# DLRM tower on one core: the last two table products in two halves of the batch, unused matmuls at the start, transposes and third layers moved

### What does this kernel compute?

```python
e = jnp.stack([tbl_f[ids[:, f]] for f in range(26)], axis=1)       # (512, 26, 128), f32
combined = jnp.concatenate([dense[:, None, :], e], axis=1)         # (512, 27, 128)
gram = jnp.einsum('bfd,bgd->bfg', combined, combined)
z = jnp.concatenate([dense, gram[:, iu, ju], dense], axis=1)       # 128 + 351 + 128
h = relu(z @ W_top1 + b_top1)                                      # 607 -> 512
h = relu(h @ W_top2 + b_top2)                                      # 512 -> 256
y = h @ W_top3                                                     # 256 -> 1
```

### Which lines change?

The last two tables (10 and 11 in the order of `ONEHOT`) are multiplied by `half_product`, first for samples 0 to 255 into `gram`, ahead of pairs(0), then for samples 256 to 511 into the two banks of `layer`, behind pairs(0). Each half matmul has 256 columns. ACT copies each half of both tables at once (`copy_halves`), and the pairs of tiles 2 and 3 and the first layer of tile 0 wait for the second copy. `first_layer` can be called for some of its four blocks, and its waits are for the tile before's relus and, for tiles 1 and 2, its copied y, instead of the copied y alone. The third layer of tile 2 writes to a bank of `turned`. Transposes of tiles 2 and 3 and three of the third layers stand at other places. PE first runs 12 f32 matmuls on a block of zeros that DVE sets. The three tables of 1,250 rows move from the end to places 1 to 3, with ACT's share of chunks. The ids come from a DRAM array that the host has already spread over 128 rows. In all, 12 f32 matmuls are added and 32 matmuls of 512 columns become 64 of 256.

```diff
-ONEHOT = SMALL + MEDIUM[:3]
+ONEHOT = SMALL[:1] + MEDIUM[:3] + SMALL[1:]
...
-ACT_CHUNKS = [2, 2, 1, 2, 2, 1, 2, 2, 1, 3, 2, 2]
+ACT_CHUNKS = [2, 2, 3, 2, 2, 1, 2, 2, 1, 2, 2, 1]
...
+WHOLE = K - 2
+HALF_BATCH = BATCH // 2
+DUMMIES = 12
...
-        layer = [psum(f"layer_{i}", [P, 4, P]) for i in range(2)]
+        layer = psum("layer", [P, 2, 512])
...
-            return layer[n % 2][:, n // 2, :]
+            return layer[:, n % 2, (n // 2) * P:(n // 2 + 1) * P]
...
-        layer3_out = layer[0][0:1, 3, :]
+            return layer[:, m, 2 * P:3 * P]
+
+        def layer3_out(t):
+
+            return layer[0:1, 1, 3 * P:4 * P] if t != 2 else turned[0][0:1, 0, :]
...
-                ids = ids_onehot[first:end, :].unsqueeze(0).to_broadcast([P, end - first, BATCH])
-                sp.dma_start(ids_bc[:, first:end, :], ids).then_inc(ids_bc_loaded[g], 16)
+                sp.dma_start(ids_bc[:, first:end, :], ids_onehot[:, first:end, :]).then_inc(ids_bc_loaded[g], 16)
...
+            def half_product(i, half):
+
+                lo, hi = i % LO_BUFFERS, i % HI_BUFFERS
+                part = slice(half * HALF_BATCH, (half + 1) * HALF_BATCH)
+                if half == 0:
+                    pe.wait_ge(product_copied, (i - PRODUCT_BANKS) // 2 + 1)
+                    pe.wait_ge(hi_done, i + len(FIRST_PIECES))
+                    out = gram[:, i % PRODUCT_BANKS, 0:HALF_BATCH]
+                else:
+                    out = layer[:, i - WHOLE, 0:HALF_BATCH]
+                for c in range(CHUNKS[i]):
+                    place = (FIRST_CHUNK[i] + c) % RING
+                    if half == 0:
+                        if c < DVE_CHUNKS[i]:
+                            pe.wait_ge(dve_onehot, FIRST_DVE[i] + c + 1)
+                        else:
+                            pe.wait_ge(act_onehot, FIRST_ACT[i] + c - DVE_CHUNKS[i] + 1)
+                    pe.matmul(out, table_hi[:, hi, c, :], onehot[:, place, part],
+                              start=(c == 0), stop=False)
+                    if half == 0 and c % LO_CHUNKS == 0:
+                        pe.wait_ge(lo_done, FIRST_LO[i] + c // LO_CHUNKS + 1)
+                    last = pe.matmul(out, table_lo[:, lo, c, :], onehot[:, place, part],
+                                     start=False, stop=(c == CHUNKS[i] - 1))
+                last.then_inc(half_made, 1)
...
-                    pe.wait_ge(product_copied, (K + 1) // 2)
+                    pe.wait_ge(product_copied, WHOLE // 2 + 1)
                 else:
+                    pe.wait_ge(product_copied, WHOLE // 2 + 1 + t // 2)
                     pe.wait_ge(z_merged, 4 * t)
...
-            def first_layer(t):
+            def first_layer(t, ns=range(NT_1)):
                 pe.wait_ge(z_merged, 4 * (t + 1))
                 if t == 0:
                     pe.wait_ge(z_dense, 16 * len(DENSE_STRIPS))
                     pe.wait_ge(w1_summed, W1_PIECES)
-                else:
-                    pe.wait_ge(y_copied, t)
-                for n in range(NT_1):
+                    pe.wait_ge(product_copied, WHOLE // 2 + 2)
+                if t:
+                    pe.wait_ge(h2_act, t)
+                for n in ns:
+                    if n == 1 and t:
+                        pe.wait_ge(h2_dve, t)
+                    if n == 1 and t in (1, 2):
+                        pe.wait_ge(y_copied, t)
...
-                    last = pe.matmul(layer3_out, w3_sb[:, m:m + 1], h2[:, m, :],
+                    last = pe.matmul(layer3_out(t), w3_sb[:, m:m + 1], h2[:, m, :],
                                      start=(m == 0), stop=(m == NT_2 - 1))
                 last.then_inc(y_done, 1)
+
+            pe.wait_ge(dummy_set, 1)
+            for _ in range(DUMMIES):
+                pe.matmul(layer1_out(0), h1[:, 0, :], h1[:, 0, :], start=True, stop=True)
...
             product(9)
-            product(10)
-            product(11)
+            half_product(10, 0)
+            half_product(11, 0)
             transposes(1, [2, 3])
             pairs(0)
+            half_product(10, 1)
+            half_product(11, 1)
             transposes(2, [0, 1])
             pairs(1)
+            transposes(2, [2])
             first_layer(0)
+            transposes(2, [3])
             second_layer(0)
-            transposes(2, [2, 3])
+            pairs(2)
+            transposes(3, [0])
             third_layer(0)
-            pairs(2)
             first_layer(1)
+            transposes(3, [1])
             second_layer(1)
-            transposes(3, [0, 1])
-            third_layer(1)
             transposes(3, [2, 3])
             pairs(3)
+            third_layer(1)
             first_layer(2)
             second_layer(2)
+            first_layer(3, [0])
             third_layer(2)
-            first_layer(3)
+            first_layer(3, [1, 2, 3])
             second_layer(3)
             third_layer(3)
...
-            act.dma_start(ids_bc[:, 0, :], ids_onehot[0:1, :].to_broadcast([P, BATCH])).then_inc(ids_bc_loaded[0], 16)
+            act.dma_start(ids_bc[:, 0, :], ids_onehot[:, 0, :]).then_inc(ids_bc_loaded[0], 16)
...
+            def copy_halves(half):
+                act.wait_ge(half_made, 2 * (half + 1))
+                bank = WHOLE % PRODUCT_BANKS
+                both = (gram[:, bank:bank + 2, 0:HALF_BATCH], layer[:, :, 0:HALF_BATCH])[half]
+                act.activation(slots(half * HALF_BATCH, HALF_BATCH, WHOLE, 2), both.rearrange("p k s -> p s k"),
+                               ACT.Copy).then_inc(product_copied, 1)
...
             copy_turned(1, [1])
+            make_onehot(11)
             copy_products(8)
-            make_onehot(11)
-            copy_products(10)
+            copy_halves(0)
             copy_turned(1, [2, 3])
             act.wait_ge(params_loaded, 16)
             act.wait_ge(w1_summed, W1_PIECES)
-            copy_columns(0, 0)
-            copy_columns(0, 1)
-            copy_columns(0, 2)
-            copy_columns(0, 3)
+            for j in range(4):
+                copy_columns(0, j)
+            copy_halves(1)
             copy_turned(2, [0, 1])
...
             copy_columns(1, 3)
+            copy_turned(2, [2, 3])
             relu_2(0)
-            copy_turned(2, [2, 3])
+            copy_columns(2, 0)
             copy_y(0)
-            copy_columns(2, 0)
             relu_1(1, 0)
             copy_columns(2, 1)
             relu_1(1, 2)
             copy_columns(2, 2)
             copy_columns(2, 3)
+            copy_turned(3, [0, 1])
             relu_2(1)
-            copy_turned(3, [0, 1])
-            copy_y(1)
             copy_turned(3, [2, 3])
             copy_columns(3, 0)
+            copy_y(1)
             relu_1(2, 0)
             copy_columns(3, 1)
             relu_1(2, 2)
             copy_columns(3, 2)
             copy_columns(3, 3)
             relu_2(2)
+            relu_1(3, 0)
             copy_y(2)
-            relu_1(3, 0)
             relu_1(3, 2)
             relu_2(3)
             copy_y(3)
...
+            dve.memset(h1[:, 0, :], 0.0).then_inc(dummy_set, 1)
...
-        feed("ids_onehot_dram", low_halves(ids[sample][:, ONEHOT].T)),
+        feed("ids_onehot_dram", np.broadcast_to(low_halves(ids[sample][:, ONEHOT].T), (P, K, BATCH))),
```

More of the change, by code:

```diff
@@ L207, in tower @@
         product_copied = sem("product_copied")
+        half_made = sem("half_made")
+        dummy_set = sem("dummy_set")
         rows_landed = [[sem(f"rows_{t}_{g}") for g in range(len(GROUPS))] for t in range(TILES)]
@@ L243, in layer1_out @@
         def layer1_out(n):
-            return layer[n % 2][:, n // 2, :]
+            return layer[:, n % 2, (n // 2) * P:(n // 2 + 1) * P]
         def layer2_out(m):
-            return layer[m][:, 2, :]
-        layer3_out = layer[0][0:1, 3, :]
+            return layer[:, m, 2 * P:3 * P]
+        def layer3_out(t):
+            return layer[0:1, 1, 3 * P:4 * P] if t != 2 else turned[0][0:1, 0, :]
         block = ctx.enter_context(nc.Block())
@@ L502, in copy_products @@
             def copy_products(i):
-                count = min(2, K - i)
-                act.wait_ge(chunk_used, FIRST_CHUNK[i + count])
-                both = gram[:, i % PRODUCT_BANKS:i % PRODUCT_BANKS + count, :].rearrange("p k s -> p s k")
-                act.activation(slots(0, BATCH, i, count), both, ACT.Copy).then_inc(product_copied, 1)
+                act.wait_ge(chunk_used, FIRST_CHUNK[i + 2])
+                both = gram[:, i % PRODUCT_BANKS:i % PRODUCT_BANKS + 2, :].rearrange("p k s -> p s k")
+                act.activation(slots(0, BATCH, i, 2), both, ACT.Copy).then_inc(product_copied, 1)
+            def copy_halves(half):
[4 more added lines that the diff above has]
+                               ACT.Copy).then_inc(product_copied, 1)
             def copy_turned(t, groups):
@@ L532, in copy_y @@
                 act.wait_ge(y_done, t + 1)
-                act.activation(y_row[0:1, t * P:(t + 1) * P], layer3_out, ACT.Copy).then_inc(y_copied, 1)
```

(1 more changed line is left out.)

### What did one profiled run look like?

How to read it: one execution, slowest core, us unless ns; L and a number is a source line. 1 busy time by engine, 2 the same in 40 slices (tenths; PEclk the granted TensorE clock), 3 DMA queues, 4 the chain that set the end, 5 groups by cost and what they waited for, 6 DMA issues and landing times.

```text
span 118.1 us, 2555 instructions
## 1 busy us (share of the span) xinstructions
PE 98.6 (83%) x984; PEld 86.6 (73%) x984; DVE 77.5 (66%) x214; ACT 75.5 (64%) x162; POOL 66.4 (56%) x60
## 2 busy tenths in 40 slices
PE   0059999999999999999989029998899859993992
PEld 0057788888888888888879029997799849992990
DVE  5889999999999999999500860088108810386111
ACT  2398969999999899993062950288128850682120
POOL 0777777878877877777877777776710000000000
PEclk9999999999999999999999855999999999999999
DMA  2899999679999911111155121221210000000000
GB/s 75 214 386 394 386 391 356 189 221 311 149 309 310 375 40 44 47 39 44 36 96 98 46 67 44 54 65 44 60 35 6 0 0 3 6 0 0 0 6 1
DMA packets 6445, 14.60 MB, mean 124 GB/s; under 512 B 1946, under 2 KB 2754, under 8 KB 6413
## 3 DMA queue, kind: packets, MB, share of 16 engines
q1 hardware_dynamic: 4208, 10.59, 27.5%
q0 software_dynamic: 1792, 3.67, 11.1%
q10 hardware_dynamic: 432, 0.18, 1.0%
HBM read 14.43 MB, written 0.00 MB: 122 GB/s over the span
## 4 chain that ended last, share of the span: by engine, by line
PE 73%; DVE 11%; ACT 7%; DMA 4%; issue 2%; SPq 1%; DVEq 0%; ACTq 0%
PE gram L348 21%; PE gram L352 21%; PE gram L382 15%; PE layer L400 11%; DVE z L655 10%; DMA table_raw<-tbl_dram 4%; ACT z L520 3%; PE turned L367 3%; PE layer L420 2%; PE layer L412 2%; DVE h L665 1%; ACT h L525 1%; ACT feats L506 1%; ACT feats L513 1%; SPq L258 1%
## 5 line engine op out<-in xcount | busy, mean ns | idle before, releaser
L321 POOL DMA_INDIRECT rows<-tbl_dram,ids_sb x56 | 66.2, 1181 | 19.4 <-issue 16.2
L348 PE MATMUL gram<-onehot,table_hi 128*128 128x512 f32 x102 | 41.9, 411 | 7.1 <-ACT table_hi L472 7.1
L352 PE MATMUL gram<-onehot,table_lo 128*128 128x512 f32 x102 | 41.2, 404 | 0.0
L655 DVE COPY_PREDICATED z<-mask_sb,gram 27x128 f32<-27x128 int32 (+1 forms) x64 | 17.8, 278 | 29.1 <-ACT z L520 28.2
L620 DVE TENSOR_SCALAR onehot<-ids_bc,const_sb 128x512 fp32r<-128x512 int16 x80 | 35.7, 472 | 0.6 <-DMA const_sb<-consts_dram 0.6
L348 PEld LDWEIGHTS gram<-onehot,table_hi 128*128 128x128 f32 x102 | 20.1, 197 | 11.3 <-ACT table_hi L472 7.1
L520 ACT ACTIVATE z<-gram 27x128 f32<-27x128 f32 (+1 forms) x64 | 16.3, 255 | 18.1 <-PE gram L382 17.2
L352 PEld LDWEIGHTS gram<-onehot,table_lo 128*128 128x128 f32 x102 | 20.1, 197 | 4.1
L382 PE MATMUL gram<-feats 128*64 128x54 f32 x512 | 17.5, 235 | 6.3 <-DVE z L655 5.1
L382 PEld LDWEIGHTS gram<-feats 128*64 128x64 f32 x512 | 17.1, 150 | 7.1 <-ACT feats L513 6.2
L626 DVE TENSOR_TENSOR table_lo<-table_raw,table_hi 128x256 fp32r<-128x256 f32 x51 | 20.7, 406 | 0.0
(11 more groups left out here) (20 smaller groups left out, 24.8 us busy)
## 6 DMA issues: line engine op xcount, KB each, us to landing
table_raw<-tbl_dram SPq DMA_DIRECT2D x8, 512.0 KB, 5.8
table_raw<-tbl_dram SPq DMA_DIRECT2D x3, 640.0 KB, 6.8
ids_bc<-ids_onehot_dram SPq DMA_DIRECT2D x2, 512.0 KB, 8.5
w<-w_first_dram SPq DMA_DIRECT2D x4, 256.0 KB
rows<-tbl_dram,ids_sb POOLq DMA_INDIRECT x56, 4.2
w_sb<-w_dram SPq DMA_DIRECT2D x1, 512.0 KB, 5.7
ids_bc<-ids_onehot_dram SPq DMA_DIRECT2D x1, 384.0 KB, 6.4
table_raw<-tbl_dram SPq DMA_DIRECT2D x2, 128.0 KB, 3.4
```

Source lines behind the costliest of these rows:

```text
L321: pool.indirect_dma_start(rows[:, t % ROW_TILES, n, :], None, tables[f], bass.IndirectOffsetOnAxis(ap=ids_sb[:, t, n:n + 1], axis=0),).the ...
L348: pe.matmul(gram[:, bank, :], table_hi[:, hi, c, :], onehot[:, place, :], start=(c == 0), stop=False)
L352: pe.matmul(gram[:, bank, :], table_lo[:, lo, c, :], onehot[:, place, :], start=False, stop=(c == CHUNKS[i] - 1)).then_inc(chunk_used, 1)
L655: last = dve.copy_predicated(z_view(t, q, j), mask, column_view(q, j, 0))
```

### How fast was the old version?

| what | us |
|---|---|
| median of 3 runs | 127.73 |
| lowest, highest | 120.06, 130.67 |
| profiled execution, its own time | 120.37 |
| its span, first to last instruction | 118.1 |
| PE busy in the span | 98.6 |
| DVE busy | 77.5 |
| ACT busy | 75.5 |
| POOL busy | 66.4 |
| mean granted clock of PE | 0.971 |

### What did the forecast say?

The prediction took PE work plus PE's gaps as the bound, with DVE just as full during the table products. Gains of 3.33 + 1.7 + 0.55 + 0.5 + 0.35 = 6.4 took 120.37 to 114.0; 1.0 added gave 115.0, range 111.5 to 122.5.

### Faster or slower?

Run time went down by 4.8%.

| | before | after |
|---|---|---|
| median of 4 runs each | 123.90 us | 114.22 us |
| lowest, highest | 119.57, 130.67 | 113.41, 114.30 |
| profiled execution, span | 120.37, 118.1 | 114.23, 112.0 |

The ratio is 0.952 (95% interval 0.944 to 0.960); it is taken over undisturbed runs, since one kernel's runs can lie 11 us apart. Why they do is the second half of this document.

The account below looks back on a forecast made before the run.

Parts of the forecast that it names:

- the 1.0 added to it: Whole run: allowance on the summed 114.0 for low clock, between 0 and 1.7, giving 115.0.
- pairs(0) earlier, set by DVE: End of the table products: DVE's last one-hot rows set the end, a shorter copy follows, pairs(0) at 56.82; 3.33 us gained.
- pairs(1) at full clock: Between pairs(0) and pairs(1): second halves cut PE's idle from 5.06 to 1.4, pairs(1) takes 3.9; 1.7 us gained.
- tile 0's layers: Between pairs(1) and pairs(2): moved third layer leaves PE free earlier, so pairs(2) starts 7.35 after pairs(1) ends; 0.55 us gained.
- tile 1's layers: Between pairs(2) and pairs(3): 9.1 instead of 9.6, set by ACT's copies and bias step; 0.5 us gained.
- tail: Last first layer: its first quarter goes when merges are done, saving about 0.85, of which 0.5 is given back; 0.35 us gained.
- First halves: Tables 10 and 11 ahead of pairs(0): half matmuls 0.12 each, DVE last, end at 56.05 instead of 58.91, copy 0.57.
- counting them as 0: Start of the products: the 12 unused matmuls could give 2.5 us but count as 0, because DVE is late next.
- Rival (a): The clock falls once more, at 64.5 to 66.85 or 52.3 to 56; costs 1.7 to 3.5, giving 116 to 118; chance 0.25.
- The rule about transposes: Before pairs(1): transposes don't count as PE being busy in the same way, so the clock could fall after 0.93 + 1.4.
- Rival (c): Wide runs stay for a reason outside PE's gaps (DMA, gathers); median about 121, still faster in a comparison; chance 0.16.
- priced at 0: Ahead of pairs(3): last gather issued at 85.09 takes 0.94, rows wanted at 89.6, 3.5 us to land; counted as 0.

Follow-up runs that it names:

- the traces with 9 and 10: Kernel before with 18 unused matmuls ahead of pairs(1) (9 slow products), median 122.49 us; kernel before with gathers of tile 0 only (10), median 119.31 us.
- only the gap filled: Kernel before with 18 unused f32 identity matmuls in PE's gap ahead of pairs(1), nothing else: 122.49 us (117.85 to 126.28).
- the run of 115.13: The traced one of six more runs of the changed kernel, repeated word for word: 115.13 us; the six ran 113.42 to 123.08.

### Why was the prediction right, and where it was not?

The worked sum, 114.0, was within 0.3 of the result; the 1.0 added to it was wrong, and the forecast of 115.0 stayed near because that step is small. By its steps, in us gained (each measured gain is the distance between the two traces less the gains of the rows above it):

| step | predicted | measured in the trace |
|---|---|---|
| pairs(0) earlier, set by DVE | 3.33 | 60.15 - 56.96 = 3.19 |
| pairs(1) at full clock | 1.7 | 75.80 - 70.92 - 3.19 = 1.69 |
| tile 0's layers | 0.55 | 83.69 - 78.29 - 4.88 = 0.52 |
| tile 1's layers | 0.5 | 97.19 - 91.25 - 5.40 = 0.54 |
| tail | 0.35 | 118.1 - 112.0 - 5.94 = 0.16 |

- **First halves.** Right with its reason: 0.12 a half matmul, DVE last, end at 56.13. The run without unused matmuls shows that counting them as 0 was right here. The copy took 0.64 where 0.57 was worked out; that is half of the 0.14 missed. The 3.19 belongs to the trace that the sum starts from, with its 12 slow products. In the traces with 9 and 10 pairs(0) starts at 59.42 and 59.58 without the halves, which leaves 2.5 and 2.6. So there is some luck in how well the sum fits.
- **Clock.** Right: the run with only the gap filled has the 1.7 alone. Rival (a) did not come in any stretch that the prediction named: 1.00 in 52.5 to 56.0 and in 64.8 to 67.05. It came in one that it did not name, behind the unused matmuls in the run of 115.13, where DVE set the stage and it cost nothing. The rule about transposes made no difference; 1.25 us idle behind 1.00 us of transposes, where the fall before took over 2 us of idle time, can't decide it.
- **Layers.** Right, and the run with the moves undone agrees on their sum. **Tail:** the third layer was put between the two parts of the last first layer, and the parts take 1.08 + 2.78 = 3.86 us where the whole took 113.12 - 109.47 = 3.65 up to the second layer, before; the sum had left out these 0.2. The row of the second layer, before:

```profile
113.12 1.99 PE L412 MATMUL layer<-h,w_sb 128*128 128x128 f32 x16
```

- **The 1.0 for the clock.** This step failed. It took the wide runs of the kernel before for the clock's doing; with only the gap filled they stayed at up to 126.28, and without the late gathers they were gone. Rival (c) had the cause, in a word ("gathers"), and the wrong conclusion: it let the median stay at 121, but none of the changed kernel's four runs was late. Late runs do occur in this kernel, one in ten so far, so a median without any owes something to luck.
- **The gathers** were priced at 0 with 3.5 us of room behind the end of the last one. In the changed kernel's trace it is issued at 87.58, 2.5 later than the earlier trace rows, and ends at 88.5, which leaves 1.1 us before its rows are wanted at 89.6; rows were late by 0.2 at one weight load. Right in that run, but thinner than it was said to be. That GpSimd's order was untouched was no reason for 0: what changes from run to run is how long a gather takes.

### What carries over to other kernels?

Find the engine that will be last once the gap is closed before pricing what fills it: 2.5 us of slow matmuls were worth 0.4 to 1.2 in one kernel and nothing in the stage of the other that DVE sets. Splitting the last producer so that its second half fills the next stall pays twice, by the earlier start and by the clock that no longer falls. Where runs of one kernel spread by 10 us, look for the single instruction whose length jumped in a bad run's trace, not in a good one's.

### What was not expected of the hardware?

A gather on GpSimd beside a DVE that never pauses is usually slowed, by 0.2 to 0.7 us, but once it is caught it can be held until DVE stops. The caught one lasted 16.55, 13.95, 10.24 and 6.52 us in four traces, from 41.77, 45.10, 48.10 and 51.88 on. Three of the rows stand here, from the undone moves, the whole tables and the kernel without unused matmuls:

```profile
45.10 13.95 POOL L327 DMA_INDIRECT rows<-tbl_dram,ids_sb  x1 [0.30 <-issue]
48.10 10.24 POOL L327 DMA_INDIRECT rows<-tbl_dram,ids_sb  x1 [0.30 <-issue]
51.88 6.52 POOL L327 DMA_INDIRECT rows<-tbl_dram,ids_sb  x1 [0.30 <-issue]
```

Each ended 0.8 us after DVE's last instruction of the stage, and a gather alone takes 0.94, so it had hardly begun when DVE stopped. Even the good traces have one that ends 0.8 us behind DVE: 2.50 us from 56.07 before, 2.80 from 55.76 after, 2.50 from 58.06 with the pauses. The earlier one is caught, the more it costs: PE waited 5.9 and 5.8 us in all for rows with the two longest, 1.3 with the shortest. With the one of 10.24 it waited 2.4, in a gap in which it had to wait for DVE's merges anyway, and the run took 117.95. With a wait of 0.18 us on DVE at each table none of ten runs was late. What decides the moment at which a gather is caught stays open.
